# Projection groups between scores and values of a block, copied denominators, three raw buffers and bf16 mean parts

**Profiler page.** How to read it: one execution, slowest core, us unless ns; L and a number is a source line. 1 busy time by engine, 2 the same in 40 slices (tenths; PEclk the granted TensorE clock), 3 DMA queues, 4 the chain that set the end, 5 groups by cost and what they waited for, 6 DMA issues and landing times.

```text
span 2200.5 us, 35562 instructions; the slowest of 8 cores (2178.2 to 2200.5 us)
## 1 busy us (share of the span) xinstructions
PE 1980.3 (90%) x11474; PEld 948.2 (43%) x11474; DVE 1304.9 (59%) x1753; ACT 901.5 (41%) x1255; POOL 30.4 (1%) x61
## 2 busy tenths in 40 slices
PE   3798898989898999886897789999999999999997
PEld 2544354445354455431233334444444444444443
DVE  5456566657666666641346646555477776664666
ACT  2354454545454555677571144444333232000004
POOL 0000000000000000001000000000000000000000
PEclk9899899999999999997998989999999999999999
DMA  8578788778888777749112089988699888434533
GB/s 228 146 184 212 205 228 228 227 211 240 231 241 222 228 212 216 231 149 173 41 39 96 20 301 340 347 305 306 212 339 353 306 305 288 172 135 134 186 140 153
DMA packets 108144, 469.27 MB, mean 213 GB/s; under 512 B 13504, under 2 KB 30656, under 8 KB 75072
## 3 DMA queue, kind: packets, MB, share of 16 engines
q1 hardware_dynamic: 99616, 432.82, 59.8%
q0 software_dynamic: 8208, 34.08, 9.3%
q10 hardware_dynamic: 144, 0.11, 0.0%
HBM read 480.46 MB, written 8.39 MB: 222 GB/s over the span
## 4 chain that ended last, share of the span: by engine, by line
PE 72%; DMA 13%; DVE 6%; issue 4%; ACT 3%; SPq 1%; DVEq 0%; ACTq 0%; POOL 0%; POOLq 0%
PE pS L825 18%; PE pU L678 10%; PE pS L866 6%; PE pU L687 6%; DMA STG<-x_rest 5%; PE pAV L825 4%; PE pDN L825 4%; DMA STG<-w_t 4%; PE pU L713 4%; PE pAV L777 4%; PE pU L866 3%; PE pS L754 3%; PE pU L697 3%; PE pDN L784 2%; PE pAV L866 2%
## 5 line engine op out<-in xcount | busy, mean ns | idle before, releaser
L825 PE MATMUL pS<-X,WT 128*128 128x512 bf16 x1888 | 414.5, 380 | 2.2 <-ACT X L1257 1.3
L1047 DVE TENSOR_SCALAR WT<-FS,ST 128x2048 bf16<-128x2048 f32 x130 | 167.2, 1286 | 231.5 <-DMA FS<-w_t 90.5
L1300 ACT ACTIVATE EX<-pS,CF 128x1024 bf16<-128x1024 f32 (+1 forms) x320 | 297.6, 988 | 13.1 <-PE pS L754 12.7
L678 PE MATMUL pU<-XL,WQK 128*128 128x512 bf16 x1232 | 290.3, 390 | 2.1 <-ACT XL L1195 2.1
L825 PEld LDWEIGHTS pS<-X,WT 128*128 128x128 bf16 x1888 | 185.0, 98 | 226.1 <-issue 5.3
L1334 ACT ACTIVATE JK<-FS 128x2048 bf16<-128x2048 f32 x88 | 168.2, 1911 | 271.2 <-DMA FS<-w_t 268.9
L678 PEld LDWEIGHTS pU<-XL,WQK 128*128 128x128 bf16 x1232 | 119.6, 100 | 152.0 <-issue 30.2
L687 PE MATMUL pU<-WV,XL 128*128 128x256 bf16 x1536 | 182.4, 279 | 1.7 <-ACT RAW L1215 1.7
L1050 DVE TENSOR_TENSOR WT<-WT,LQ 128x2048 bf16<-128x2048 bf16 x132 | 161.8, 1225 | 14.1 <-DVE LQ L1048 0.5
L1048 DVE TENSOR_SCALAR LQ<-FS,ST 128x2048 bf16<-128x2048 f32 x130 | 166.4, 1280 | 0.0
L687 PEld LDWEIGHTS pU<-WV,XL 128*128 128x128 bf16 x1536 | 151.8, 100 | 32.9 <-issue 10.9
(11 more groups left out here) (141 smaller groups left out, 2028.4 us busy)
## 6 DMA issues: line engine op xcount, KB each, us to landing
FS<-w_t SPq DMA_DIRECT2D x218, 1024.0 KB, 7.8
STG<-x_rest SPq DMA_DIRECT2D x104, 512.0 KB, 6.6
STG<-x_rest_t SPq DMA_DIRECT2D x104, 512.0 KB, 5.8
STG<-w_t SPq DMA_DIRECT2D x88, 512.0 KB, 7.1
XI<-x_loc SPq DMA_DIRECT2D x12, 1024.0 KB, 11.0
ROT<-RAW SPq DMA_DIRECT2D x160, 64.0 KB, 3.3
WV<-wv_t POOLq DMA_DIRECT2D x8, 1024.0 KB, 12.8
WQK<-wq_t POOLq DMA_DIRECT2D x16, 512.0 KB, 9.5
```

The lines of the kernel that those rows point to most:

```text
L678: ins = t.matmul(dst[:, :], w[:, dc * 128:(dc + 1) * 128], xl(dc, c0, c0 + 512), start=(dc == 0), stop=(dc == 15))
L825: ins = t.matmul(FB[n % 6], wtile(i)[:, dc * 128:(dc + 1) * 128], x2(dc, th), start=(dc == 0), stop=(dc == 15))
L1047: sig(v.tensor_scalar(WT[i % 4][:, :], src, RG(m), 0.5, ALU.mult, ALU.is_gt), v_own)
L1300: sig(s.activation(ex3(st)[:, :, c0:512], pS[k][:, :].rearrange("p (h q) -> p h q", h=2)[:, :, c0:512], AF.Exp, bias=BL(kt) if a < 15 else ...
```

**Old kernel.**

| what | value |
|---|---|
| median of 3 runs | 2208.63 us (2203.95 to 2402.36) |
| profiled execution, its own time | 2202.11 us |
| span of its slowest core | 2200.5 us |
| TensorE busy | 1980.3 us, 90% |
| VectorE busy | 1304.9 us, 59% |
| ScalarE busy | 901.5 us, 41% |
| mean DMA rate | 213 GB/s |
| mean granted TensorE clock of the eight cores | 0.952 to 0.960 |

**Reference program.**

```python
def _layernorm(x, axis=-1, eps=1e-5): ...

# attention: heads of 64, 30 local and 2 global; hidden x is (1, 8192, 2048)
q, k, v = (einsum('blh,ph->blp', hidden, W) per head for W in (Wq, Wk, Wv))
q, k = apply_rope(q, k, pos, pos)
ql, qg = (q[:, :30], q[:, 30:])
...
out_local = sliding_window_attention_blockwise(ql, kl, vl, 1024)
    # blocks of 1024 queries see their own 1024 keys and the 512 before, causal
out_global = global_attention(qg, kg, vg)      # causal over all 8192
out = concatenate([out_local, out_global], axis=1)
return einsum('blp,hp->blh', out, Wo) + bo

# feed-forward with ternary weights, h = 5632
def _quantize(w):
    gamma = jnp.mean(jnp.abs(w))
    return jnp.clip(jnp.round(w / (gamma + EPS)), -1.0, 1.0)
x1 = x @ _quantize(w1).T;  x2 = x @ _quantize(w2).T
hidden = sigmoid(x1) * x2
return hidden @ _quantize(w3).T

x = x + _layernorm(_L0_attn_ref(_layernorm(x), Wq, Wk, Wv, Wo, bo))
x = x + _layernorm(_L0_ffn_ref(_layernorm(x), w1, w2, w3))
```

**Change tried.** On TensorE the planned groups of a slot now stand between `scores(b)` and `values(b - 1)`. At the end of a run ScalarE copies the denominators in float32 to RCP, between the two exponentials of a block, and VectorE forms DH and DL from RCP. AVC alone now gives pAV free, and the copy gives pDN free. RAW and ROT have three buffers in place of two, while GT and MB have one in place of two. The mean is split by VectorE into three bf16 parts, which TensorE adds in six bf16 matmuls in place of two in float32, and "m" groups stand earlier in the plan. The groups of the output projection are spread over 32 slots, with the last of the first half behind the attention. For the second half of the tokens ScalarE applies the first norm of the output in place of VectorE. In the feed-forward net the first float32 weight tiles are fetched earlier and in another order, and at the start the weights wait for more tiles of x.

```diff
--- before.py
+++ after.py
@@ -131,15 +131,18 @@
             c += 1
     for k, sx in xs.items():
         put(sx[1] + 2, "t", (k,))
-        put(stat_slot(xs, k) + 2, "m", (k,))
+        put(xs[k - 1][0] if k else stat_slot(xs, k) + 2, "m", (k,))
     put(L14 + 2, "g", (0,))
     for tc in range(8):
         for hs in range(4):
             if tc < 4:
-                put(G1 + 2 + 7 * tc + (0, 2, 4, 5)[hs], "o", (tc, hs), 2)
+                if (tc, hs) == (3, 3):
+                    put(NB + 1, "o", (tc, hs))
+                else:
+                    put(G1 + 2 + 8 * tc + 2 * hs, "o", (tc, hs), 2)
             else:
                 put(NB + 3 + 4 * (tc - 4) + hs, "o", (tc, hs))
-        e = G1 + 2 + 7 * tc + 6 if tc < 4 else NB + 3 + 4 * (tc - 4) + 3
+        e = G1 + 2 + 8 * tc + 7 if tc < 3 else NB + 1 if tc == 3 else NB + 3 + 4 * (tc - 4) + 3
         for h in range(2):
             put(e + 6, "w", (tc, h))
     small = ("bc", "m", "t", "w", "g")
...
@@ -353,6 +363,8 @@
         qb = lambda p: QG[:, :] if p == 15 else QB[:, (p % 2) * 1024:(p % 2) * 1024 + 1024]
         kb = lambda p: KB[:, (p % 2) * 1536:(p % 2) * 1536 + 1536]
         vr = lambda g, tt: VR[:, ((g % 2) * 12 + tt) * 256:((g % 2) * 12 + tt) * 256 + 256]
+        rawb = lambda j, W: RAW2[:, 0:W] if j % 3 == 2 else RAW[:, (j % 3) * 512:(j % 3) * 512 + W]
+        rotb = lambda j, W: ROT2[:, 0:W] if j % 3 == 2 else ROT[:, (j % 3) * 512:(j % 3) * 512 + W]
         vg = lambda kt: VG[:, kt * 128:(kt + 1) * 128]
         ex3 = lambda s: EX[:, (s % 4) * 1024:(s % 4 + 1) * 1024].rearrange("p (h q) -> p h q", h=2)
         stg = lambda i: STG[:, (i % 4) * 1024:(i % 4 + 1) * 1024]
...
@@ -477,8 +491,8 @@
 
         FORD = []
         for j in range(NF):
-            if j >= 2:
-                FORD.append(("q", 0, j))
+            if j + 2 < NF:
+                FORD.append(("q", 0, j + 2))
             FORD.append(("a", 1, j))
         for j in range(NF):
             FORD.append(("q", 1, j))
...
@@ -520,13 +535,13 @@
 
                 j = ROPE_N[n]
                 W = 256 if USERS[n][0] == "x" else 512
-                raw = RAW[:, (j % 2) * 512:(j % 2) * 512 + W]
-                rot = ROT[:, (j % 2) * 512:(j % 2) * 512 + W]
+                raw = rawb(j, W)
+                rot = rotb(j, W)
                 y.wait_ge(a_u, EV_N[n])
-                if j >= 2:
-                    y.wait_ge(v_rp, j - 1)
-                y.dma_start(rot[0:128:2, :], raw[1:128:2, :]).then_inc(l_rot[j % 2], 16)
-                y.dma_start(rot[1:128:2, :], raw[0:128:2, :]).then_inc(l_rot[j % 2], 16)
+                if j >= 3:
+                    y.wait_ge(v_rp, j - 2)
+                y.dma_start(rot[0:128:2, :], raw[1:128:2, :]).then_inc(l_rot[j % 3], 16)
+                y.dma_start(rot[1:128:2, :], raw[0:128:2, :]).then_inc(l_rot[j % 3], 16)
 
             def stage(i):
                 it = ITEM_LIST[i][1]
...
@@ -565,6 +574,12 @@
                         swap(n)
                 for i in LOAD_AT.get(b, []):
                     stage(i)
+                for c in range(NCH):
+                    if b == (XS[c - 1][1] + 4 if c else 0):
+
+                        if c:
+                            y.wait_ge(v_rp, ROPE_N[USER[("x", c - 1)]] + 1)
+                        y.dma_start(GT[:, :], d_tr.ap()[c]).then_inc(l_gt, 16)
 
             y.wait_ge(v_it, len(ITEM_LIST))
             y.wait_ge(v_rp, len(ROPE_N))
@@ -578,20 +593,27 @@
             y.wait_ge(t_av, NB)
             for j in range(2):
                 y.dma_start(PW[:, j * 2048:(j + 1) * 2048], d_w1.ap()[j]).then_inc(l_pw[j], 16)
+            def fstage(i):
+                kind, m, j = FORD[i]
+                y.dma_start(fs(i), (d_w1, d_w2, d_w3)[m].ap()[j]).then_inc(l_f[i % 4], 16)
+
+
+            fstage(0)
             for tc in range(5, 8):
                 y.wait_ge(v_r1, tc if tc == 5 else tc - 1)
                 y.wait_ge(l_xr, 16 * tc)
                 y.dma_start(XR[obuf(tc)][:, :], d_xl.ap()[512 + tc * 128:640 + tc * 128, :]
                             ).then_inc(l_xr, 16)
-            y.wait_ge(v_r1, 8)
+            y.wait_ge(v_r1, 7)
+            fstage(2)
+            fstage(3)
             y.wait_ge(v_x2, 8)
             y.wait_ge(a_u, EV_N[USER[("w", 7, 1)]])
-            for i, (kind, m, j) in enumerate(FORD):
-                if i >= 4:
-                    y.wait_ge(*f_free(i - 4))
-                elif i == 0:
-                    y.wait_ge(v_u, EV_N[USER[("o", 7, 3)]])
-                y.dma_start(fs(i), (d_w1, d_w2, d_w3)[m].ap()[j]).then_inc(l_f[i % 4], 16)
+            y.wait_ge(v_u, EV_N[USER[("o", 7, 3)]])
+            fstage(1)
+            for i in range(4, len(FORD)):
+                y.wait_ge(*f_free(i - 4))
+                fstage(i)
             for t in range(8):
                 y.wait_ge(v_y, t + 1)
                 y.dma_start(d_y.ap()[t * 128:(t + 1) * 128, :], OUT[t][:, :]).then_inc(l_y, 16)
@@ -611,11 +633,13 @@
                     g.wait_ge(t_u, USER[("v", gr - 1, 5)] + 1)
                 g.dma_start(WV[:, :], d_wv.ap()[gr]).then_inc(l_wv, 16)
 
-            g.wait_ge(l_x[0], 16)
+            g.wait_ge(l_x[1], 16)
             vload(0)
+            g.wait_ge(l_x[2], 16)
             wload(WORD[0])
+            g.wait_ge(l_x[3], 16)
             wload(WORD[1])
-            g.wait_ge(v_xn, 8)
+            g.wait_ge(v_xn, 11)
             g.dma_start(WK15[:, :], d_wk.ap()[15]).then_inc(l_w15, 16)
             g.dma_start(WV15[:, :], d_wv15.ap()).then_inc(l_w15, 16)
 
@@ -702,7 +726,7 @@
                     t.wait_ge(a_u, EV_N[USER[("x", c)]])
                     ins = turn(dst.bitcast(BF16), VT[:, (c % 2) * 256:(c % 2) * 256 + 256], 2)
                 elif u[0] == "bc":
-                    t.wait_ge(v_av, u[1] + 1)
+                    t.wait_ge(v_dl, u[1] + 1)
                     t.matmul(dst[:, :], SEL, DH[:, :], start=True, stop=False)
                     ins = t.matmul(dst[:, :], SEL, DL[:, :], start=False, stop=True)
                 elif u[0] == "o":
@@ -720,12 +744,14 @@
                 elif u[0] == "m":
 
                     c = u[1]
-                    t.wait_ge(v_st, c + 1)
-                    t.wait_ge(l_t, 48)
+                    t.wait_ge(v_mp, c + 1)
                     for k in range(2):
-                        ins = t.matmul(dst[:, k * 128:(k + 1) * 128],
-                                       MV(c)[:, 2 * k:2 * k + 1].to_broadcast([128, 128]), IDF,
-                                       start=True, stop=True)
+                        t.matmul(dst[:, k * 128:(k + 1) * 128],
+                                       MP(c, k, 0), IDE, start=True, stop=False)
+                        t.matmul(dst[:, k * 128:(k + 1) * 128], MP(c, k, 1), IDE,
+                                 start=False, stop=False)
+                        ins = t.matmul(dst[:, k * 128:(k + 1) * 128], MP(c, k, 2), IDE,
+                                       start=False, stop=True)
                 elif u[0] == "g":
                     t.wait_ge(v_sm, 1)
                     ins = t.matmul(dst[:, 0:1], ONEF, SUM1, start=True, stop=True)
@@ -761,6 +787,7 @@
                 r, a, qc, tiles, first, last = BLOCKS[b]
                 if first and r:
                     t.wait_ge(v_av, r)
+                    t.wait_ge(a_dh, r)
                 t.wait_ge(a_e, STEP[(b, 1)] + 1)
                 if first and a < 15:
                     t.wait_ge(a_u, EV_N[USER[("v", a // 2, 5 if qc else 3)]])
@@ -805,10 +832,10 @@
             for b in range(NB + 1):
                 if b < NB:
                     scores(b)
+                for n, part, parts in PLAN.get(b, []):
+                    user(n, part, parts)
                 if b:
                     values(b - 1)
-                for n, part, parts in PLAN.get(b, []):
-                    user(n, part, parts)
 
             def wtile(i):
                 return WT[i % 4]
...
@@ -959,12 +986,21 @@
                         own()
                         sig(v.bn_aggr(MV(c)[:, 0:2], BNS(0)), v_own)
                         sig(v.bn_aggr(MV(c)[:, 2:4], BNS(1)), v_st)
+                        mean = MV(c).rearrange("p (t m) -> p m t", t=2)[:, 0, :]
+                        own()
+                        sig(v.tensor_copy(MPC(c, 0), mean), v_own)
+                        own()
+                        sig(v.tensor_tensor(MRE(0), mean, MPC(c, 0), ALU.subtract), v_own)
+                        own()
+                        sig(v.tensor_copy(MPC(c, 1), MRE(0)), v_own)
+                        own()
+                        sig(v.tensor_tensor(MPC(c, 2), MRE(0), MPC(c, 1), ALU.subtract), v_mp)
                 elif it[0] == "d":
                     _, c, q = it
                     v.wait_ge(a_u, EV_N[USER[("m", c)]])
                     if c:
                         v.wait_ge(t_u, USER[("x", c - 1)] + 1)
-                    mb = MB[:, (c % 2) * 256:(c % 2) * 256 + 256].unsqueeze(1).to_broadcast([128, 4, 256])
```

(101 more changed lines are left out.)

**Outcome.** Slower: a run takes 1.3% more time than it did.

The changed kernel is slower: 2233.7 us (median of 4, 2232.91 to 2239.76) against 2208.0 us, a ratio of 1.0129 with a 95% interval of 1.0103 to 1.0154. The profiled execution's slowest core has a span of 2237.8 us. Executions in which one die ran at a lower clock, one of the four behind the 2208.0 us among them, are left out of all ratios, and of the medians and ranges of the experiments. Kernels that ran on different chips are compared by their ratios to the kernel before, which took 2201.3 us beside four of the experiments and 2198.9 us beside the other two.

The account below looks back on a forecast made before the run. TensorE, busy for 90% of the span, was taken to bound the kernel. Savings of 15 (attention), 8 (clock), 8 (feed-forward weights), 5 (projection) and 3 us (loads of x) sum to 39 us, giving 2170 us, range 2125 to 2215.

Parts of the forecast that it names:

- The step with the second exponential: Attention run ends: the next scores wait for ScalarE's copy and one exponential, about 1.5 us in 31 run ends, 47 us.
- the netting: Attention: most of 64 us of waits for DL and masks go, 47 us come back, net about 15 us faster.
- The third raw buffer: Local-head stage: breaks a ring where ScalarE stood 3.23 us for VectorE's QB, holding back exponentials and loads; no separate saving.
- The clock: Attention: shorter idle stretches of TensorE give perhaps 8 us through a higher granted clock.
- The savings outside the attention: Feed-forward weights fetched ahead remove the 8.6 us WT wait; projection saves some 5 us; early x loads about 3 us.
- The rival: Attention: VectorE's lag stays, 47 us come on top, other savings cover half, about 2235 us; no chance of its own.

**Why the prediction was wrong.**

The forecast was 2170 us, faster, with a range up to 2215 us; the kernel took 2233.7 us, 1.3% slower.

**The main cause.** At the end of each of the 32 runs a chain leads from the last values over ScalarE's copy of the denominators, the casts and subtraction of VectorE (AVC, DH, DL) to TensorE's broadcast. (AVC is the copy of the weighted values, DH the denominators rounded to bf16, DL the rest that the rounding left.) Before the change a long group of 3.6 us of matmuls stood between the values and the next scores, and the chain ran behind it. The change put that group ahead of the values, so only 0.6 us of scores is left to hide the chain, and the second of these scores waits for an exponential that is queued behind the copy. TensorE's waits rose from 26.1 to 65.6 us for exponentials and fell from 56.5 to 34.6 us for DL, together from 82.6 to 100.2 us. With the group alone put back the kernel ran at 0.991 (0.9883 to 0.9937) of the time of before, where the full change is at 1.0129 (1.0103 to 1.0154); with the group left in its new place but the copy behind the exponentials and the broadcast behind the next group it took 2165.0 us, 0.9821 (0.9792 to 0.9851). Both give the chain a group to run behind, and both turn the loss into a gain. Putting the group back is the direct evidence; the second kernel may also gain by its own two moves, which were not tried without the group's new place.

**The step with the second exponential was right in kind and near in size.** The prediction said that copy and exponential would hold the next scores for about 1.5 us in 31 run ends, 47 us. Scores then waited for exponentials in 64 cases in place of 43, longest 1.6 us, 39.5 us more, and about as much more on every core.

**The step that failed is the netting: that most of the 64 us of waits for DL and the masks would go.** 45.3 us of them stayed, 34.6 us for DL and 10.7 us for the masks. (The 64 us leave out one wait of the broadcast for DL, 7.3 us. With it the slowest core went from 71.1 to 45.3 us, and the eight cores from 51 to 71 us to 35 to 45 us: about a third went, not most.) The prediction itself had worked out that DL is ready 2.1 us after the values, and then counted that and the 1.5 us as one cost. When VectorE is on time they are nearly one. But the long DL waits of before came from VectorE being late: at one run end of the kernel before it began AVC 5.5 us after the values had ended, and the next values waited 2.51 us for DL. The broadcast stands at the same place after the next scores as the first values of the new run did, and nothing in the change gave VectorE more time there. So a late VectorE still costs most of what it did, up to 8.7 us at once, and every punctual run end now costs something as well. The two gates, the second scores and the broadcast, also stand side by side: with the copy moved behind the exponentials alone, the exponentials' waits fell by 41.2 us and DL's rose by 51.0 us, and the ratio was 1.0111 (1.0074 to 1.0148), hardly less than 1.0129. With the broadcast moved alone it was about 1.002, from two executions. Both together gave 0.9821.

**The third raw buffer was oversold.** ScalarE's 43.6 us of waits for VectorE's QB in the local-head stage did vanish. Yet with the groups behind the values again, two buffers in place of three cost only 0.5% (0.9963 against 0.991). TensorE's values waited in that stage for the late engines, VectorE or ScalarE, for 26.3 to 36.9 us over the eight cores with three buffers and for 25.5 to 46.5 us with two. So the buffer helped some cores, but removing a wait of ScalarE did not remove the lateness of VectorE. What keeps VectorE late was not isolated. In the run end at 411 us it had stood 1.15 us for a tile of weights (STG<-w_t) and then reduced for 2.50 us with AVC still to come; over the stage it stood 50.4 us for such tiles, 56.7 us before the change.

**The clock went the other way.** The prediction added 8 us for fewer idle stretches. Between 100 and 900 us the granted clock fell from 0.95 to 0.93 on the profiled core; it was 0.97 in the kernel of 2165.0 us. Just after the run end at 411 us, where TensorE stood for 1.60 and 1.80 us with 0.4 us of scores between, the changed kernel's windows show:

```profile
413.50:419.00 5.50, 4.32 (x11) 1.55 (x12) 5.40 (x7) 2.57 (x4) 0.00 (x0) 0.50 0.76 244
```

A granted clock of 0.50 is 1.2 of 2.4 GHz, and the group of 16 matmuls that began there took 5.77 us where it takes 3.61 us at full clock. The Trainium skill ("TensorE: Matmul & The Clock Gate", "What's actually happening") describes these two levels, the lower one for an array that was idle. The trace agrees in the levels; the lower one lasted on here while the array was busy for 4.32 of 5.50 us. So at this run end a wait of 3.4 us was paid for again with about 2 us. The kernel before paid too, but less: at the same run end it stood once, for 2.51 us, its clock was 0.54 from 408 to 411 us, and its next group of 16 took 4.06 us.

**The savings outside the attention, 16 us in the forecast, did not come.** At the start TensorE's wait for the normalised x was 37.1 us before and 41.0 us after. The output projection's wait for APR, its own result that VectorE takes up, was 13.8 and is 14.0 us. In the feed-forward net the ternary weights did come earlier: the 8.6 us wait for WT is gone. But the new order of fetching puts four of these tiles ahead of the fourth tile whose absolute values ScalarE sums, where two stood before, and ScalarE takes the first sigmoid only after the fourth such sum. TensorE filled its six banks and waited 8.8 us for HID, the sigmoids, instead: the wait changed its name. That this order is the reason is read from the code and the trace; it was not tried alone.

**The rival was named.** The prediction's strongest way to the other side was that VectorE's lag stays and the 47 us come on top, with 2235 us. That is the mechanism that the runs showed, yet the stated range ended at 2215 us, 20 us below it. That its 2235 us lie so near to the 2233.7 us is in part luck: it counted every wait for DL as staying and half of the other savings as coming, while a third of the waits for DL and masks went, the savings outside the attention did not come, and the clock fell.

The move alone, in the kernel before, costs 0.6% (1.0058, 1.0037 to 1.0079), and about 2.2% among the other parts. The changed kernel has one more cast in the chain (0.42 us) and the copy ahead of an exponential, but the copy's place accounts for little of the difference: behind the exponentials the ratio was still 1.0111. How the rest splits stays open, as does which other part beside the third buffer makes the change a gain with the groups put back.

**What to carry to other kernels.**

Before moving a long piece of work on the limiting engine, list every chain that runs behind it, and ask what hides each of them afterwards; here one group hid a chain of copy, casts and broadcast at 32 run ends, and moving it cost more than the mask waits it relieved. When two waits end close together, removing one mostly renames it: with ScalarE's copy moved the kernel gained 0.2%, with the broadcast moved 1.1%, with both 3.0%. Where the limiting engine waits for a late engine, removing another engine's wait for that late engine may bring little, here 0.5%; find what makes it late first. And compare waits over all cores: the slowest core alone hid here what the third buffer did.

**What the runs showed of the hardware.**

Two short stops of the array were followed by a slow stretch: 1.60 and 1.80 us of idle time with 0.4 us of scores between them, and then 5.5 us at a granted clock of 0.50. At the same run end of the kernel before, one stop of 2.51 us was followed by 0.54 from 408 to 411 us.

Over the local-head stage the granted clock of the slowest core was 0.93 after the change, 0.96 with the groups put back, and 0.97 with both consumers moved, at 97, 71 and 74 us of idle time. Idle time alone does not set it: in the kernel before with the groups moved, TensorE stood for 100 us of the same stage at a clock of 0.95, as much as the kernel before had with 78 us. What makes the difference was not tried.
